# Scans of a two-layer image block: backward chunks in one transfer that steps backwards, and the skip term added on VectorE

## What was changed

Each pair of backward chunks (and four for the rates) is described by one access pattern whose row index steps by -1, for loads, for stores and for the loads of `first`. The loads of `first` stand ahead of the other loads of a batch, and the rates of one pair are loaded in each batch. `skip` gets two buffers. GpSimd still makes the skip product, but in the first half VectorE adds it to the result, in a second operation, and GpSimd's `add_skip` is gone. The waits are counted anew.

```diff
-        ds, skip = S.sb("ds", [128, NDIR, DI]), S.sb("skip", [128, DI])
+        ds, skip = S.sb("ds", [128, NDIR, DI]), S.sb2("skip", [128, DI])
...
-            return c + 1 if P == 0 else 0
+            return c + 1 - SECOND if P == 0 and c >= SECOND else 0
+
+        def adds_after(n):
+
+            P, c = unit(n)
+            return n >= 0 and (P == 0) == (c < SECOND)
...
+        def backwards(dram, P, c, n=2):
+
+            image = dram.rearrange("(w h) c -> w h c", h=SIDE)
+            first, last = SIDE - 1 - c, SIDE - 1 - c - n
+            rows = slice(first, last if last >= 0 else None, -1)
+            return image[:, rows] if P == 0 else image[rows].rearrange("w h c -> h w c")
...
                 sp.dma_start(u[P][s][there], two_chunks(u_dram[0], P, c)[:, :, 0:XW]).then_inc(sem, 16)
-                for j in range(2):
-                    sp.dma_start(u[P][s][back, j], chunk(u_dram[1], P, c + j, 1)[:, 0:XW]).then_inc(sem, 16)
+                sp.dma_start(u[P][s][back], backwards(u_dram[1], P, c)[:, :, 0:XW]).then_inc(sem, 16)
                 sp.dma_start(bz[P][s][there].rearrange("p j t n -> p j (t n)"), two_chunks(bc_dram, P, c)[:, :, values(P)]).then_inc(sem, 16)
-                for j in range(2):
-                    sp.dma_start(bz[P][s][back, j].rearrange("p t n -> p (t n)"), chunk(bc_dram, P, c + j, 1)[:, values(P + 2)]).then_inc(sem, 16)
+                sp.dma_start(bz[P][s][back].rearrange("p j t n -> p j (t n)"), backwards(bc_dram, P, c)[:, :, values(P + 2)]).then_inc(sem, 16)
...
                 sp.dma_start(two_chunks(dram, P, c), y[P][s][there]).then_inc(stored[P][s], 16)
-                for j in range(2):
-                    sp.dma_start(chunk(dram, P, c + j, 1), y[P][s][back, j]).then_inc(stored[P][s], 16)
+                sp.dma_start(backwards(dram, P, c), y[P][s][back]).then_inc(stored[P][s], 16)
...
             for batch in range(NBATCH):
-                if batch % 2 == 0 and batch // 2 + 2 < NG:
-                    load_rates(batch // 2 + 2)
                 for P in range(PAIRS):
+                    if MIDDLE < batch < NBATCH - 1:
+                        load_first(P, batch + 1)
                     if batch + NBUF - 1 < NBATCH:
                         load(P, batch + NBUF - 1)
+                if batch // 2 + 2 < NG:
+                    load_rates(batch % 2, batch // 2 + 2)
                 if 0 <= batch - AHEAD_AT < NB:
                     ahead.load_block(sp, batch - AHEAD_AT, z_dram)
-                if MIDDLE + 1 < batch + 1 < NBATCH and batch > MIDDLE:
-                    for P in range(PAIRS):
-                        load_first(P, batch + 1)
...
-                after(pool, added[P], additions(n) - 1)
-                pool.tensor_tensor(skip[:], buffer(u, n)[:, 0:DI], ds[:, 0], ALU.mult).then_inc(skipped, 1)
-
-            def add_skip(n):
-
-                P, c = unit(n)
-                done(pool, toff_ready, n)
-                pool.wait_ge(skipped, c + 1)
-                pool.tensor_tensor(toff[P][:], toff[P][:], skip[:], ALU.add).then_inc(added[P], 1)
+                if c >= 2:
+                    done(pool, y_ready, n - 2 * PAIRS)
+                pool.tensor_tensor(skip[c % 2][:], buffer(u, n)[:, 0:DI], ds[:, 0], ALU.mult).then_inc(skipped, 1)
...
-                if (n - 1) % PAIRS and (n - 1) // PAIRS >= SECOND:
-                    pe.wait_ge(visited, (n - 1) // PAIRS + 1 - SECOND)
+                if adds_after(n - 1):
+                    pe.wait_ge(visited, visits(n - 1))
...
-                if P == 0 or c < SECOND:
+                if adds_after(n):
+                    dve.tensor_tensor(mine, yd_ps[:, 0:DI], toff[P][:], ALU.add).then_inc(visited, 1)
+                    if P == 0:
+                        dve.wait_ge(skipped, c + 1)
+                        more = skip[c % 2][:]
+                    else:
+                        wait_first(dve, P, c // 2)
+                        more = first[P][c // 2 % 2][:, c % 2]
+                    dve.wait_ge(visited, visits(n))
+                    dve.tensor_tensor(mine, mine, more, ALU.add).then_inc(y_ready[P], 1)
+                else:
                     dve.tensor_tensor(mine, yd_ps[:, 0:DI], toff[P][:], ALU.add).then_inc(y_ready[P], 1)
```

More of the change, by code:

```diff
@@ L1305, in scans @@
         halves = lambda t: t[:].rearrange("p (h t c) -> p t h c", h=HEADS, t=2)
-        N_LOADS = 6 * 16
+        N_LOADS = 4 * 16
         part = lambda at: slice(at * HALF, (at + 1) * HALF)
@@ L1333, in additions, with visits @@
             P, c = unit(n)
-            return c + 1 if P == 0 else 0
+            return c + 1 - SECOND if P == 0 and c >= SECOND else 0
+        def adds_after(n):
+            P, c = unit(n)
+            return n >= 0 and (P == 0) == (c < SECOND)
+        def visits(n):
+            return len([k for k in range(n + 1) if adds_after(k)])
         def stores_ahead(batch):
@@ L1345, in wait_first @@
                 s = batch % 2
-                eng.wait_ge(first_in[P][s], len(range(MIDDLE + 2 + (MIDDLE + s) % 2, batch + 1, 2)) * 3 * 16)
+                eng.wait_ge(first_in[P][s], len(range(MIDDLE + 2 + (MIDDLE + s) % 2, batch + 1, 2)) * 2 * 16)
         def wait_stored(eng, P, batch):
-            after(eng, stored[P][batch % 2], stores_ahead(batch) * 3 * 16)
+            after(eng, stored[P][batch % 2], stores_ahead(batch) * 2 * 16)
             if batch == MIDDLE + 2:
                 eng.wait_ge(carried[P], 4 * 16)
+        there, back = slice(0, SIDE), slice(HALF, HALF + SIDE)
         def positions(t):
@@ L1361, in slices_of @@
             return range(min(2 * n + LEAD, NG * SLICES), min(2 * n + LEAD + 2, NG * SLICES))
[L1363 to L1367, removed]
         def two_chunks(dram, P, c):
@@ L1379, in _ @@
         def _(sp):
-            there, back = slice(0, SIDE), slice(HALF, HALF + SIDE)
             values = lambda k: slice(k * 2 * NS, (k + 1) * 2 * NS)
-            def load_rates(g):
-                after(sp, rates_ready, g - 1)
-                for P in range(PAIRS):
[L1387 to L1392, removed]
             def load(P, batch):
@@ L1412, in store, with load_rates, load_first @@
                 sp.dma_start(two_chunks(dram, P, c), y[P][s][there]).then_inc(stored[P][s], 16)
-                for j in range(2):
-                    sp.dma_start(chunk(dram, P, c + j, 1), y[P][s][back, j]).then_inc(stored[P][s], 16)
+                sp.dma_start(backwards(dram, P, c), y[P][s][back]).then_inc(stored[P][s], 16)
+            def load_rates(P, g):
+                after(sp, rates_ready, g - 1)
+                c = g * CHUNKS
+                image = u_dram[0].rearrange("(w h) c -> w h c", h=SIDE)[:, :, XW:UW]
+                forwards = image[:, c:c + CHUNKS] if P == 0 else image[c:c + CHUNKS].rearrange("w h c -> h w c")
+                sp.dma_start(raw[g % 2][there, P], forwards).then_inc(rates_in[g % 2], 16)
+                sp.dma_start(raw[g % 2][back, P], backwards(u_dram[1], P, c, CHUNKS)[:, :, XW:UW]).then_inc(rates_in[g % 2], 16)
+            def load_first(P, batch):
+                s, c, twin = batch % 2, 2 * batch, NBATCH - 1 - batch
+                sp.wait_ge(stored[P][twin % 2], (stores_ahead(twin) + 1) * 2 * 16)
+                sp.wait_ge(first_blank, PAIRS * 2)
+                if batch > MIDDLE + 2:
+                    done(sp, y_ready, (c - 3) * PAIRS + P)
+                sp.dma_start(first[P][s][there], two_chunks(first_drams[P], P, c)).then_inc(first_in[P][s], 16)
+                sp.dma_start(first[P][s][back], backwards(first_drams[P], P, c)).then_inc(first_in[P][s], 16)
             def carry(P, j):
@@ L1421, in carry @@
                 sp.dma_start(theirs[there, 1 - j], mine[back, j]).then_inc(carried[P], 16)
[L1423 to L1432, removed]
             sp.wait_ge(raw_blank, 4)
-            load_rates(0)
+            for P in range(PAIRS):
+                load_rates(P, 0)
             for P in range(PAIRS):
                 load(P, 0)
-            load_rates(1)
+            for P in range(PAIRS):
+                load_rates(P, 1)
             sp.dma_start(ds[:], a["ds"][0].partition_broadcast(128)).then_inc(ds_in, 16)
@@ L1464, in _ @@
                 for s in range(2):
-                    sp.wait_ge(stored[P][s], 3 * 16 * stores_ahead(NBATCH + s))
+                    sp.wait_ge(stored[P][s], 2 * 16 * stores_ahead(NBATCH + s))
             ahead.wait_loads(sp)
@@ L1541, in _ @@
                     add_first(n)
-                elif P == 0:
-                    add_skip(n)
                 if P == 1 and c + 1 < SECOND:
@@ L1647, in take_rates @@
                 after(act, summed, g - 1)
-                act.wait_ge(rates_in[g % 2], (g // 2 + 1) * PAIRS * (1 + CHUNKS) * 16)
+                act.wait_ge(rates_in[g % 2], (g // 2 + 1) * PAIRS * 2 * 16)
                 for P in range(PAIRS):
@@ L1676, in decays_between @@
```

(6 more changed lines are left out.)

## The program it belongs to

```python
dt = jax.nn.softplus(dts + dt_bias.reshape(K * R))
ys = _ssd_chunk_scan(xs_h, dt, A, Bs, Cs, R) + xs_h * Dmat
ys = ys.reshape(B, L, K, d_inner)
y = ys[:, :, 0] + ys[:, ::-1, 2] + unT(ys[:, :, 1]) + unT(ys[:, ::-1, 3])
...
# _ssd_chunk_scan, per chunk
xdt = xc * dtc[..., None]
Y_diag = jnp.einsum('bcqhn,bcshn,bchqs,bcshp->bcqhp', Cc, Bc, Lmat, xdt)
states = jnp.einsum('bcqhn,bchq,bcqhp->bchpn', Bc, decay_last, xdt)
...   # scan: S = chunk_decay * S + states, each chunk sees the S before it
Y_off = jnp.einsum('bcqhn,bchpn,bchq->bcqhp', Cc, prev, jnp.exp(Acum))
```

## The kernel as it stood

| | |
|---|---|
| median of 3 executions | 1136.87 us (1133.06 to 1144.03) |
| profiled execution | 1135.09 us, span 1133.3 us on its slowest core |
| busy, share of the span | PE 83%, PEld 72%, DVE 52%, ACT 46%, POOL 46% |
| granted clock of the cores | 0.922 to 0.931 |
| queue of the SyncE transfers | 151470 packets, 149.31 MB, 49.2% of 16 engines' span |

### Its profile

The page is one execution under the profiler, slowest core; times in us unless marked ns, Lnnn a source line. Parts: engine busy times, 40 slices in busy tenths (PEclk is TensorE's granted clock), DMA queues, the critical chain, the costliest instruction groups (busy, mean ns, idle before and its releaser), DMA issues. The chain is left out here.

```text
span 1133.3 us, 33756 instructions; the slowest of 8 cores (1114.3 to 1133.3 us)
## 1 busy us (share of the span) xinstructions
PE 944.1 (83%) x13774; PEld 817.9 (72%) x13774; DVE 587.5 (52%) x1004; ACT 516.0 (46%) x1125; POOL 523.2 (46%) x571
## 2 busy tenths in 40 slices
PE   2299996989896968999844999999899788898298
PEld 1277775989895955777743888888798778796176
DVE  1622221011135735888982566666567566677463
ACT  2144442434433315779853544444444334341385
POOL 2310000000005034764512999999968667688341
PEclk9999998889897978999986999999989889899599
DMA  9266687688705001243664654666645565552871
GB/s 179 79 176 190 183 199 170 224 212 204 204 2 160 1 9 65 77 152 115 187 190 115 160 136 133 163 163 174 181 109 144 161 171 142 156 165 88 198 193 49
DMA packets 152339, 163.68 MB, mean 144 GB/s; under 512 B 73801, under 2 KB 146089, under 8 KB 150122
## 3 DMA queue, kind: packets, MB, share of 16 engines
q1 hardware_dynamic: 151470, 149.31, 49.2%
q10 hardware_dynamic: 716, 12.21, 4.0%
HBM read 101.55 MB, written 66.46 MB: 148 GB/s over the span
## 5 line engine op out<-in xcount | busy, mean ns | idle before, releaser
L1675 ACT ACTIVATE sc_e<-sc_ps_diff 128x384 f32<-128x384 f32 x224 | 100.0, 503 | 220.3 <-PE sc_ps_diff L1574 219.8
L1613 PE MATMUL sc_ps_yd<-sc_xdt,sc_m 64*56 64x32 f32 x5376 | 167.3, 217 | 29.3 <-DVE sc_y L1745 24.8
L1613 PEld LDWEIGHTS sc_ps_yd<-sc_xdt,sc_m 64*56 64x56 f32 x5376 | 154.6, 132 | 45.0 <-issue 34.1
L1574 PE MATMUL sc_ps_diff<-sc_rates,kernel_span_masks 128*128 128x96 bf16 x2352 | 125.2, 211 | 3.6 <-ACT sc_e L1675 1.7
L1574 PEld LDWEIGHTS sc_ps_diff<-sc_rates,kernel_span_masks 128*128 128x128 bf16 x2352 | 108.7, 101 | 11.3 <-issue 3.2
L110 POOL TENSOR_TENSOR mo_gl<-space,mo_gh 96x1344 fp32r<-96x1344 f32 x1 | 4.4, 4393 | 229.0 <-ACT mo_gh L703 229.0
L1493 POOL TENSOR_TENSOR sc_xdd<-sc_xdt,sc_ecum 128x384 f32<-128x384 f32 x112 | 97.0, 866 | 16.0 <-issue 1.7
L1484 POOL TENSOR_TENSOR sc_xdt<-sc_u 128x384 f32<-128x384 f32 x112 | 94.4, 843 | 20.4 <-PE sc_ps_yd L1613 16.2
L1718 DVE TENSOR_TENSOR sc_m<-sc_e,sc_ps_misc 128x672 f32<-128x672 f32 x112 | 94.3, 842 | 16.0 <-PE sc_ps_misc L1582 16.0
L650 ACT COPY tp_o<-tp_ps_op 56x896 f32<-56x896 f32 x36 | 59.4, 1650 | 88.5 <-PE tp_ps_op L605 88.5
L1745 DVE TENSOR_TENSOR sc_y<-sc_ps_yd,sc_toff 128x384 f32<-128x384 f32 x84 | 46.8, 558 | 100.9 <-POOL sc_toff L1516 37.9
(11 more groups left out here) (209 smaller groups left out, 2191.9 us busy)
## 6 DMA issues: line engine op xcount, KB each, us to landing
sc_u<-u SPq DMA_DIRECT2D x56, 178.5 KB
sc_u<-u SPq DMA_DIRECT2D x112, 89.2 KB
so_y<-y SPq DMA_DIRECT2D x28, 336.0 KB, 9.5
toeplitz<-tables SPq DMA_DIRECT2D x56, 126.0 KB
gated_w<-pr_xo SPq DMA_DIRECT2D x56, 126.0 KB
gated_h<-pr_xo SPq DMA_DIRECT2D x56, 126.0 KB
bc<-space SPq DMA_DIRECT2D x14, 448.0 KB
u<-space SPq DMA_DIRECT2D x14, 448.0 KB
```

The lines of the kernel that those rows point to most:

```text
L1574: ins = pe.matmul(diff_ps[:, t % 2, at * GH:(at + 1) * GH], span_masks.spans(q), rates[g % 2][:, r].rearrange("p x h -> p (x h)"), start=( ...
L1613: ins = pe.matmul(yd_ps[half * HALF:half * HALF + SIDE, cols], m_[P][rows, h], xdt[P][rows, cols], start=True, stop=True)
L1675: act.activation(e[g % 2][:, :, :, at.start:at.stop].rearrange("p x h q -> p (x h) q"), diff_ps[:, t % 2, 0:len(at) * GH].rearrange("p (q ...
```

## On the chip

Run time went down by 0.51%.

The changed kernel takes 1130.71 us (median of 21 executions) against 1136.87 us for the kernel before, measured beside it. The ratio is 0.9949, with a 95% interval of 0.9931 to 0.9968. The predicted time was 1088 us, in a range of 1068 to 1110 us. The profiled execution has a span of 1124.4 us on its slowest core, which is core 0; the slowest core before was core 7. Two cores of one execution differ by up to 11 us in one half of the scans, so rows of the slowest cores serve as examples here, and stretches are compared by the mean of all eight cores.

A forecast was written before the change was run, and what follows sets the result against it. The prediction took GpSimd, with TensorE nearly full, to bound the first half and late transfers from SyncE's full queue the second. 14 + 35 + 3 = 52 us off 1137, some perhaps taken back, gave 1088 us, range 1068 to 1110.

The forecast's parts named there:

- The first half's gain: First half of the scans: GpSimd, full at 3.5 us a unit, loses the skip addition; 3.25 us expected, 14 us saved.
- The hand-over between the halves: Middle of the scans: might, with the shared memory, take back some of the 52 us; no size given.
- The limit of the second half: Second half of the scans: GpSimd waited 29.5 us for stored first-half results, late because SyncE issues back to back.
- the waits go, and with them the clock's drops: Second half: fewer issues and first-half loads in front end the waits and clock drops; 3.35 us a unit instead of 4.0.
- the second half's term: Second half of the scans: 54 units each 0.65 us faster, 35 us saved.
- The start: Before the scans: rates and first chunks come after about six fewer issues, 3 us less of TensorE's idle time.
- the strongest way to the other side: Backward transfers: 0.5 us more of SyncE for each of 200-odd would give about 1145 us; chance of slower 0.03.
- all three terms: The predicted savings: first half 14 us, second half 35 us, start 3 us.

## Afterwards

### Why the prediction was wrong

The main cause of the small gain: the change removed one late transfer and made another one late. It moved the rates, which ScalarE copies once per group of eight units, from the head of every second batch in SyncE's order to a place behind all other loads of a batch, one pair per batch, so that the second pair also came a batch later. They then arrived 3.4 to 5.0 us after they were needed at each of the last five groups, on all eight cores. On the slowest core ScalarE waited 30.3 us for them in 12 waits, and TensorE 26.1 us behind it, where the kernel before had 29.5 us of waits for the first-half results. With the rates put back at the head and nothing else altered the kernel took 1104.64 us, 2.9% less than the kernel before, against 0.5% less for the change as made; with one pair still loaded per batch, but ahead of the batch's other loads, it took 1099.01 us in one execution, without a wait for rates once the scans ran.

Point by point, with stretches of the scans as the mean of the eight cores of a profiled execution:

- **The first half's gain was mis-sized.** The prediction read GpSimd as full (3.5 us a unit), took the skip addition from it and expected 3.25 us a unit and 14 us in all. Six groups of eight units took 169.9 us before, 166.5 in the changed kernel and 166.4 with the rates in front: a gain of 3.5 us, or 0.07 us a unit, where 48 x 0.25 = 12 were predicted. GpSimd was relieved as foreseen (on the slowest core of the changed kernel it waited 14.9 us in 140 for TensorE), but the pace hardly followed. With the skip addition put back on GpSimd and the rates still in front the six groups took 168.3 us. Cores of one execution differ by up to 8 us here, so VectorE's addition is worth perhaps 2 us of the 3.5, and the runs do not settle it. The late rates, up to 2 us at a group in this half, left no mark on its mean. TensorE is the next limit: a unit without a stall took 3.27 us in the changed kernel (from one within-chunk product at 752.22 us to the next at 755.49), and the sums of the decays come on top once per group. So 3.25 us a unit was out of reach. Even so, with the rates in front the first three of the six groups took 26.7 to 26.9 us each and the last three 28.0 to 29.7; what slows the later ones is open.
- **The hand-over between the halves was not in the sum.** Its group took 27.7 us instead of 31.1. It took 27.6 to 28.7 in all six further runs, also with the addition on GpSimd and with the transfers split again; which part of the change did it is open.
- **The limit of the second half before the change was read rightly.** The late first-half results came from SyncE's full queue. With every backward transfer split again and the new order kept (the rates in front in this run and the next), SyncE waited only 1.7 us in 170 and the kernel took 1124.69 us, with 17.2 us of waits for those results. With merged transfers and the results loaded behind the other loads, as before, it took 1101.08 us and had none. So the merging did it. The prediction gave the credit to the merging and to the new order together; the order adds nothing that can be measured.
- **The step that failed** is the sentence that after the merging "the waits go, and with them the clock's drops". It looked only at the transfers that had been late and not at those that the same edit moved back. The diff shows the move, and the old trace the slack: before, the rates of a group were issued at 833.92 to 839.90 us and read at 856.70, 17 us later. The change put the second pair's one batch later, 15.6 us on the changed kernel (from one pair's store at 854.94 us to its next at 870.56), and behind twelve other transfers, 5.5 us more (871.42 to 876.88); these two already use up the 17 us. In the changed kernel the last of them went out at 877.32 us and was wanted at 878.6. The lateness was larger in the second half (3.4 to 5.0 us at the last five groups against at most 2.0 in the first half), where four loads of first-half results also stand ahead of the rates. After such a stall TensorE's clock fell to its lower level (granted 0.50 from 884 to 888 us, after a wait of 4.2 us); from 820 to 1000 us the slowest core was granted 0.90, against 0.91 before and 0.99 with the rates in front. Five groups of the second half took 166.9 us in the changed kernel, 160.9 before and 141.2 with the rates in front: the change as made lost 6.0 us there.
- **The size of the second half's term.** Even with the rates in time the second half gave less than the predicted 35 us: 19.8 us in those five groups, where 40 x 0.65 makes 26, and nothing in the last 17 units or so, which took 54.4 us before and 54.1 with the rates in front. They had no late transfer to lose (on the slowest core before, all 29.5 us of waits for first-half results lie ahead of 1000 us), and the prediction spread the average of the whole half over them.
- **The start.** The prediction expected 3 us less of TensorE's idle time ahead of the scans. TensorE's wait for the first rates was 22.6 us before and 20.4 us in the changed kernel, and it went back to 22.5 us when the rates' backward chunks alone were loaded one by one again. So the merging of the rates gave this, 2.2 us.
- **What the prediction named as the strongest way to the other side**, that transfers stepping backwards might issue or land slowly, did not happen. Their issues took the same 0.40 us or little more, and loading the rates' backward chunks one by one made the waits longer (38.1 us) and the time 1144.97 us.

Even the kernels with the rates in time stay at 1099 to 1105 us, 11 to 17 us above the prediction, because all three terms were too large. From the kernel before to the one with the rates in front, the start of the scans gave 2.0 us, the first half 3.5, the hand-over 2.9, the second half 19.8 and the rest 0.3, together 28.5 us (the mean span of the cores fell by 27.9, from 1123.3 to 1095.4 us), and 52 were predicted. TensorE, busy for 173 of 180 us in the second half by then, leaves little more to take.

### What to carry to other kernels

When transfers are issued by one engine in program order, an edit that reorders them has to be read for what it moves back as well as for what it moves forward: for each transfer take its issue time and the start of its reader from the old trace, and subtract the issues that now stand ahead. Reduce the number of issues first, since that frees all of them; once the issuing engine has waits of its own, the order matters only for what has the least slack. And put what a whole group waits for ahead of the loads that have more slack: standing ahead of the twelve other transfers of its batch was enough for the rates, even right behind a store for which the queue waits.

### What the runs showed of the hardware that was not expected

An access pattern that steps backwards over two rows (or four, for the rates) costs no more to issue than one that steps forwards: 0.42 us for the rates' backward transfer beside 0.40 us for the forward one. Merging halves the issues of the backward chunks and left the bytes moved as they were.

The operation added on VectorE, whose two inputs both lie in SBUF, took 0.69 us, against 0.56 us for the addition of the same size that reads PSUM and one SBUF tile. At the same time GpSimd's decay product (one per unit, the same operation before and after) rose from 839 to 919 ns on average (single ones took up to 1.22 us), while it stayed at 841 ns in the run with the addition back on GpSimd. The Trainium skill (GPSIMD Engine Reference, 1. Specifications) says that GpSimd's interfaces to SBUF are shared with VectorE and are contended for by VectorE's instructions with two SBUF inputs; the numbers of these runs agree on GpSimd's side. An estimate of the price from these rows is some 0.16 us on GpSimd for each added operation (0.08 us on the mean of two products), and up to 0.13 us on VectorE, where the shortest of the 20 took 0.56 us; the other input memory as its cause was not taken apart. This is beside the 1.00 us of the addition that GpSimd no longer does.

VectorE's rows of the changed kernel between 640 and 780 us:

```profile
L1752 DVE TENSOR_TENSOR sc_y<-sc_y,sc_skip 128x384 f32<-128x384 f32 x20 | 13.7, 687 | 2.5 <-DVE sc_y L1744 0.5
L1754 DVE TENSOR_TENSOR sc_y<-sc_ps_yd,sc_toff 128x384 f32<-128x384 f32 x20 | 11.2, 558 | 11.0 <-PE sc_ps_yd L1611 11.0
```
